# A transformer layer on eight cores: each engine's order by slots in attention, three shared score and transpose banks, stage 0 reordered

### What does this kernel compute?

```python
x = x + attn(layernorm(x))     # x: (8, 2048, 2048) f32, one sequence a core
x = x + ffn(layernorm(x))
# attn: H=16 query heads, HKV=4 key/value heads, HD=128, rank-16 additions
q = rope(rmsnorm(x @ Wq + x @ q_A @ q_B)) * q_gain
k = rope(rmsnorm(x @ Wk + x @ k_A @ k_B));  v = x @ Wv + x @ v_A @ v_B
y = softmax(causal(q k^T * HD**-0.5)) v     # 4 query heads share a k, v head
vn = v / max(norm(v), 1e-12)
y = y - sum(y * vn) * vn
out = y @ Wproj + y @ p_A @ p_B
# ffn: the three weights are rounded to {-1, 0, 1} * mean(|W|), d_expert = 8192
out = (silu(x @ wu.T) * (x @ wg.T)) @ wd.T
```

### Which lines change?

Stage 0: the loads of a tile are issued one tile ahead, the layer norm of tile k is cut in steps that are issued between the matmuls of unit k-2, and the transposes of unit k-3 stand behind all matmuls of unit k-2 and no longer behind its first nine. Attention: the bank of the transposes becomes a third bank of `sps`, and scores, unit transposes and y transposes take the three banks in turn. A unit's aftermath and a query tile's normalization are cut in steps of one engine, which wait in queues; a slot issues at most one step from each queue, and a bank's eviction one slot after its transposes. The first half of a query tile's normalization reads PSUM at the end of its slot, the second half comes in a later one. A slot may issue two products with v. In the last group, where no units are left, the ring gets a fourth bank and y a second place. Sums of absolute values are taken where an engine has no step due, 216 and no longer 234 of them in the first three groups. The unit matmuls begin in slot 5 of a group and no longer in slot 10.

```diff
-            def unit_post(g, t, bq, bk, q_tok, k_tok):
...
+            def unit_sq_q(g, t):           # ACT: square of q
+            def unit_sq_k(g, t):           # ACT: square of k, v; copy of v
+            def unit_ss(g, t):             # DVE: sums
+            def unit_ln(g, t):             # ACT: Ln, Exp
+            def unit_qk(g, t):             # DVE: gains; frees the gps banks
+            def unit_rot(g, t):            # POOL: rotary turn, copy of v
+            def unit_transpose(g, t, i, free):   # PE, into bank i
+            def unit_evict(g, t, i):       # DVE: to qT, kT
...
-            S = tensor(frs, nc.psum_tensor, "sps", [128, 1024], F32)
+            S = tensor(frs, nc.psum_tensor, "sps", [128, 1536], F32)
             Y = tensor(frs, nc.psum_tensor, "yps", [128, 1024], F32)
-            TB = tensor(frs, nc.psum_tensor, "tps", [128, 512], F32)
+            TB = S[:, 1024:1536]
...
             for k in range(NT + 3):
-                if k < NT:
-                    ln_tok[k] = ln_tile(k)
+                if k + 1 < NT:
+                    ln_load(k + 1)
...
                 if 1 <= k <= NT:
                     ev_tok[k - 1] = ln_transpose(k - 1, ln_tok[k - 1])
+                if k < NT:
+                    rs = ln_rstd(ln_stats(k))
...
+                    while next(mms):
+                        pass
+                    unit_sq_q(0, t)
+                if k < NT:
+                    ln_shift(rs)
+                    ln_tok[k] = ln_norm(k)
                 if 1 <= k <= NT:
                     ln_lowrank(k - 1, ev_tok[k - 1])
+                if t is not None:
+                    while next(mms):
+                        pass
+                    unit_sq_k(0, t)
+                if k >= 3:
+                    unit_transpose(0, TO[k - 3], 2, t_free)
+                    t_free = unit_evict(0, TO[k - 3], 2)
+                if t is not None:
+                    unit_ss(0, t)
+                    unit_ln(0, t)
+                    unit_qk(0, t)
+                    unit_rot(0, t)
...
-            W_LATE = 10
+            ABS_A = 216
+            W_LATE = 5
...
+                def place_unit(g, t):
+                    i = turn()
+                    unit_transpose(g, t, i, r_free[i])
+                    def evict():
+                        r_free[i] = unit_evict(g, t, i)
+                    next_slot.append(evict)
+                def unit_steps(g, t, part):
+                    def do_qk(n):
+                        unit_qk(g, t)
+                        if (g, t) == (HKV - 1, TO[-1]):
+                            ring.insert(0, 3)
...
+                        for_pool.append((n + 1, do_rot))
+                    def do_rot(n):
+                        unit_rot(g, t)
+                        for_bank.append((n + 3, lambda m: place_unit(g, t)))
+                    def do_ln(n):
+                        unit_ln(g, t)
+                        for_dve.insert(0, (n + 1, do_qk))
...
+                    while next_slot:
+                        next_slot.pop(0)()
                     if n < NPAIR:
                         scores(n)
+                    if n >= bank_slot and due(for_bank, n):
+                        bank_slot = n + 2
...
                     if n < NPAIR:
                         soft(n)
-                    if n >= LAG and n - LAG < NPAIR:
-                        weigh(n - LAG)
+                    due(for_pool, n)
+                    ends = []
+                    for _ in range(2):
+                        if n_av < NPAIR and n_av <= n - LAG:
+                            if pairs[n_av][3] and n - n_av < NP_ - 1 and n < y_slot[y_place()]:
+                                break
+                            ends.append(weigh(n_av, n))
+                            n_av += 1
...
+                    if not due(for_act, n) and lag > 0 and (g < HKV - 1 or lag > 2):
+                        abs_sum("scalar", *pw_args)
...
+                    step = due(for_dve, n)
+                    if not step and half_done:
+                        half_done.pop()(n)
+                        step = True
+                    if lag > 0 and (not step or lag > 3):
+                        abs_sum("vector", *pw_args)
...
+                    for fn in ends:
+                        if fn:
+                            fn()
```

More of the change, by code:

```diff
@@ L192, in abs_piece, with abs_sum @@
                 ld = dma("sync", sems[s], slots[s], src)
[L193 to L209, removed]
+                pend.append((slots[s], col, ld, s))
+            def abs_sum(eng, slots, sems, frees):
+                buf, col, ld, s = pend.pop(0)
+                wait(eng, ld)
+                if eng == "scalar":
+                    frees[s] = op("scalar", lambda e: e.activation(
+                        buf, buf, AF.Abs, accum_out=pacc[:, col:col + 1]))
+                else:
+                    frees[s] = op("vector", lambda e: e.tensor_reduce(
+                        pacc[:, col:col + 1], buf, AX.X, ALU.add, apply_absolute_value=True))
+                abs_load(slots, sems, frees)
             frs = ExitStack()
@@ L380, in unit_mms @@
                         wait("tensor", xnT_tok[t], w_tok[g, c])
-                        op("tensor", lambda e, out=out, dt=dt, w=w, ts=ts, lo=lo, hi=hi: e.matmul(
+                        op("tensor", lambda e, out=out, dt=dt, w=w, lo=lo, hi=hi: e.matmul(
                             out, slabA[:, dt, ts], w[:, dt % 2, lo:hi],
                             start=(dt == 0), stop=False), inc=False)
-                    yield
+                        yield 2 - part
                     wait("tensor", xat_tok[t], bm_tok[g])
-                    tok = op("tensor", lambda e, out=out, g=g, ts=ts, lo=lo, hi=hi: e.matmul(
+                    unit_tok[g, t, part] = op("tensor", lambda e, out=out, lo=lo, hi=hi: e.matmul(
                         out, xat[:, ts], bm[g % 2][:, lo:hi], start=False, stop=True))
[L388 to L397, removed]
-            def unit_post(g, t, bq, bk, q_tok, k_tok):
-                nonlocal sq_free, rab_free, lss_free, mq_free
-                s = TO.index(t) % 2
+                    if part == 1 and t == TO[-1]:
+                        tok = unit_tok[g, t, 1]
+                        gemm_end[g] = tok
+                        for c in range(8):
+                            w_free[(8 * g + c) % NCH] = tok
+                        bm_free[g % 2] = tok
+                    yield 0
+                    yield 2 - part
+            def unit_sq_q(g, t):
+                bq, bk = unit_banks(g, t)
+                wait("scalar", unit_tok[g, t, 0], sq_free)
+                op("scalar", lambda e: e.activation(sq[:, 0:512], G[:, bq * 512:(bq + 1) * 512],
+                                                    AF.Square))
+            def unit_sq_k(g, t):
+                bq, bk = unit_banks(g, t)
                 vt = (g * NT + TO.index(t)) % NV
@@ L429, in unit_post @@
                 lss_free = wv_tok[g, t]
-                wait("vector", a, mq_read[0])
+            def unit_ln(g, t):
+                wait("scalar", sq_free, mq_free)
+                a = op("scalar", lambda e: e.activation(lss[:, 0:5], ss[:, 0:5], AF.Ln,
+                                                        bias=epsc[:, 1:2], scale=1.0))
+                wait("scalar", a)
+                unit_ready[g, t] = op("scalar", lambda e: e.activation(
+                    lss[:, 0:5], lss[:, 0:5], AF.Exp, bias=0.0, scale=-0.5))
+            def unit_qk(g, t):
+                nonlocal mq_free
+                s = TO.index(t) % 2
+                bq, bk = unit_banks(g, t)
+                gq = G[:, bq * 512:(bq + 1) * 512].rearrange("p (h c) -> p h c", h=4)
+                gk = G[:, bk * 512:bk * 512 + 256]
+                wait("vector", unit_ready[g, t], mq_read[0])
                 m = op("vector", lambda e: e.tensor_tensor(
@@ L433, in unit_post @@
                 mq_free = m
-                wait("vector", m, k_tok, qn_free[s], qb_free[s])
+                wait("vector", m, unit_tok[g, t, 1], qn_free[s], qb_free[s])
                 bc = mq[:, 0:4].unsqueeze(2).to_broadcast([128, 4, 64])
@@ L441, in unit_post @@
                     qb[s][:, 0:4, 64:128], gq[:, :, 64:128], bc, ALU.mult))
-                wait("vector", vfd)
+                wait("vector", vf_tok[g, t])
                 qbd = op("vector", lambda e: e.tensor_scalar(qb[s][:, 4, 64:128], gk[:, 64:128],
@@ L445, in unit_post @@
                 g_free[bk] = mq_read[0] = qbd
+                unit_ready[g, t] = qnd, qbd
+            def unit_rot(g, t):
+                nonlocal rab_free
+                s = TO.index(t) % 2
+                vt = (g * NT + TO.index(t)) % NV
+                qnd, qbd = unit_ready[g, t]
                 cb = cos[:, t:t + 1, :].unsqueeze(1).to_broadcast([128, 5, 2, 32])
@@ L503, in ln_tile, with ln_halves, ln_stats @@
                     ld = dma("sync", "xs1", xs1b, xb[rows, 1024:2048])
-                    halves = [xs[1], xs1b]
```

(165 more changed lines are left out.)

150 lines of the change are left out of this document (83 added, 67 removed).

### Where does the old version spend its time?

How to read it: one execution, slowest core, us unless ns; L and a number is a source line. 1 busy time by engine, 2 the same in 40 slices (tenths; PEclk the granted TensorE clock), 3 DMA queues, 4 the chain that set the end, 5 groups by cost and what they waited for, 6 DMA issues and landing times.

```text
span 4177.7 us, 52454 instructions; the slowest of 8 cores (4165.3 to 4177.7 us)
## 1 busy us (share of the span) xinstructions
PE 3753.4 (90%) x19072; PEld 1811.4 (43%) x19448; DVE 1828.6 (44%) x2979; ACT 974.5 (23%) x1730; POOL 534.5 (13%) x708
## 2 busy tenths in 40 slices
PE   5757767777679989999999999999999999999999
PEld 3434434444433334444444444444444444444444
DVE  3435666666433553333443333443333444333343
ACT  3325656556631124441000011000100000000000
POOL 2222232223124430000000000000000000000000
PEclk8779989899789999999999999999999999999999
DMA  5326665656734447773562221553222364222264
GB/s 124 89 62 188 180 187 174 192 167 184 183 134 141 126 166 263 271 272 131 220 234 73 79 81 71 197 221 136 72 80 76 136 234 179 81 71 81 82 230 161
DMA packets 124095, 629.69 MB, mean 151 GB/s; under 512 B 13264, under 2 KB 13584, under 8 KB 73152
## 3 DMA queue, kind: packets, MB, share of 16 engines
q1 hardware_dynamic: 96960, 469.80, 33.0%
q0 software_dynamic: 26880, 156.48, 12.1%
HBM read 555.61 MB, written 92.27 MB: 155 GB/s over the span
## 4 chain that ended last, share of the span: by engine, by line
PE 76%; DVE 10%; issue 4%; DMA 4%; ACT 3%; POOL 1%; DVEq 0%; ACTq 0%; SPq 0%; POOLq 0%
PE accps L1121 63%; PE accps L925 4%; PE gps L381 4%; DVE junk L734 2%; DMA pw<-W_up 2%; DMA pw<-W_gate 2%; PE yps L707 1%; PE sps L677 1%; DVE ss L416 1%; DVE t L727 1%; DVE yb L743 1%; DVE pacc L208 1%; ACT pring L689 1%; DVE slabB L1004 1%; PE tps L554 1%
## 5 line engine op out<-in xcount | busy, mean ns | idle before, releaser
L1121 PE MATMUL accps<-slabB,xreg 128*128 128x512 bf16 x8028 | 1764.8, 380 | 23.4 <-DVE slabB L1004 14.8
L1121 PEld LDWEIGHTS accps<-slabB,xreg 128*128 128x128 bf16 x8192 | 802.5, 98 | 985.5 <-issue 22.5
L1121 PE MATMUL accps<-slabA,xreg 128*128 128x512 bf16 x4014 | 880.4, 379 | 4.3
L1134 ACT ACTIVATE xreg<-accps,scl 128x512 f32<-128x512 f32 x256 | 175.5, 687 | 2060.7 <-PE accps L1121 2060.7
L1121 PEld LDWEIGHTS accps<-slabA,xreg 128*128 128x128 bf16 x4096 | 400.8, 98 | 483.3
L1089 DVE TENSOR_SCALAR xreg<-xreg,scl 128x2048 bf16<-128x2048 f32 x192 | 246.3, 1283 | 595.8 <-PE accps L1121 584.6
L381 PE MATMUL gps<-wq,slabA 128*128 128x256 bf16 (+1 forms) x2026 | 459.0, 356 | 13.4 <-ACT pring L689 5.7
L1092 DVE SCALAR_TENSOR_TENSOR xreg<-xreg,scl 128x2048 bf16<-128x2048 f32 x192 | 453.2, 2360 | 20.7 <-DVE xreg L1089 0.9
L1138 DVE TENSOR_TENSOR slabA<-xreg,accps 128x512 bf16<-128x512 f32 x256 | 175.3, 686 | 522.2 <-PE accps L1121 522.2
L1148 DVE SCALAR_TENSOR_TENSOR xreg<-accps,scl,xreg 128x512 f32<-128x512 f32 x256 | 192.0, 750 | 470.8 <-PE accps L1121 470.8
L689 ACT ACTIVATE pring<-sps 128x512 bf16<-128x512 f32 x544 | 312.2, 593 | 168.5 <-PE sps L677 137.8
(11 more groups left out here) (145 smaller groups left out, 1965.3 us busy)
## 6 DMA issues: line engine op xcount, KB each, us to landing
xreg<-W_down SPq DMA_DIRECT2D x128, 1024.0 KB, 7.9
pw<-W_up SPq DMA_DIRECT2D x128, 512.0 KB, 5.1
pw<-W_gate SPq DMA_DIRECT2D x128, 512.0 KB, 5.1
xreg<-W_up SPq DMA_DIRECT2D x64, 1024.0 KB, 5.1
xreg<-W_gate SPq DMA_DIRECT2D x64, 1024.0 KB, 4.8
xreg<-acc_scr POOLq DMA_DIRECT2D x64, 1024.0 KB, 7.4
acc_scr<-xreg POOLq DMA_DIRECT2D x48, 1024.0 KB, 5.3
outT<-xreg POOLq DMA_DIRECT2D x16, 1024.0 KB, 5.3
```

Of the source, the lines that this page charges most:

```text
L1121: pan_tok[k][tc] = op("tensor", lambda e, tc=tc, dt=dt, mov=mov: e.matmul(bank(st_ + tc), tern[s][:, dt * 128:(dt + 1) * 128], mov, start= ...
L1134: evict[k][tc] = op("scalar", lambda e, tc=tc, cs=cs: e.activation(silu[:, cs], bank(st_ + tc), AF.Silu, scale=scl[:, 1:2]))
```

### What were the times without the change?

| what | value |
|---|---|
| time, median of 3 runs | 4198.53 us (4179.66 to 4301.87) |
| profiled execution | 4179.52 us |
| its span | 4177.7 us (cores: 4165.3 to 4177.7) |
| mean granted TensorE clock | 0.953 to 0.958 |
| busy: PE, DVE, ACT, POOL | 90%, 44%, 23%, 13% of the span |
| the chain that ended last | PE 76%, DVE 10%, issue 4%, DMA 4%, ACT 3% |

### What was expected?

The prediction took in-order TensorE, and the short chains on other engines it waits for, as the bound in stage 0 and attention. 4180 - 100 - 40 - 20 + 10 = 4030 us, expected between 3950 and 4130.

### Did it help?

Run time went down by 2.7%.

| what | before | after |
|---|---|---|
| time, median of four runs | 4190.09 us | 4080.89 us |
| ratio after to before, 95% interval | | 0.9732 (0.9671 to 0.9793) |
| profiled execution | 4179.52 us | 4076.21 us |
| its span (cores) | 4177.7 us (4165.3 to 4177.7) | 4074.6 us (4042.5 to 4074.6) |
| chain that ended last: PE, DVE | 76%, 10% | 81%, 10% |

The kernel is faster by 2.7%. Executions in which the cores of a die ran at a lower granted clock than the others are left out of the ratio but not of the medians; in the profiled execution after, cores 6 and 7 still ran part of the projection at 0.80 to 0.85 (1300 to 1500 us, core 0 0.92 to 0.96), so stages are compared on core 0, whose span went from 4177.7 to 4051.7 us.

What follows compares the result with a forecast made beforehand.

Steps and rivals of the forecast that it cites:

- Stage 0: In stage 0, TensorE's 65.3 us wait for the rotary turn would be mostly covered behind a unit's matmuls, gaining 40 us.
- Clock: In the emptiest stretches, at granted clock 0.74 to 0.76, slow matmuls would gain something like 20 us when gaps close.
- Attention's waits: In attention, TensorE's four waits, together 192 us, would be about half taken back: 100 us.
- The third bank: In attention, three shared banks, with one-engine steps and a later y read, would aim at all four waits; no separate size.
- 10 us given back for the stream of weight pieces: Weight pieces, still with three buffers, must pass in less time: 10 us added back to the forecast.
- The way to slower: In attention, scores waiting 3.3 us at each of 48 unit and 64 y transposes: 370 us added, about 4290 us; slower: 0.08.

### Why was the prediction right, and where its sum was off?

The direction, the range and the bound of the kernel were right: TensorE, working in order, stood behind short chains, and the change took many of those waits away. The measured ratio is 0.9732 (0.9671 to 0.9793), some 110 us, where 150 us were forecast; on core 0, which is used for the stages, the span is 126 us shorter. Main cause of the gain: TensorE no longer stands in its order behind work that other engines have not finished, by two reorderings. The new order of stage 0 gave 74 us (with the old order put back alone, stage 0 ended at 285 instead of 214 us and the span of core 0 grew by 70 us). The cutting of a unit's aftermath into steps is what the 76 us of attention's first three groups hang on (issued at once again, with all else of the change in place, they took 752 us and, with the sums shared evenly, 763 us, instead of 670 us; 746 us before). That the steps would give as much without the rest of the change is not shown.

- **Stage 0: 40 us forecast, from a wait of 65.3 us for the rotary turn.** That wait fell to 7.1 us, and the idle time of TensorE there by 47 us, close to the forecast. What was missed is that the same 1,125 matmuls then took 148 us instead of 175 us, while the granted clock rose from 0.81 to 0.92 (with the old order put back, 177 us at 0.81 again).
- **Clock: 20 us forecast for matmuls that ran slowly.** The busy time of the same matmuls fell by 27 us in stage 0 and 18 us in the first three groups: 45 us. Busy time multiplied by clock stayed at 501 us in the three groups; in stage 0 it went from 142 to 136 us, so a few of the 27 us may have another cause. TensorE's clock was at one of two levels, and what a wait costs includes the matmuls at the lower one behind it: after the 16.78 us wait that ended at 948 us a scores matmul took 0.63 us, before it 0.38 us, and 0.38 us again only from 967 us on, with another wait of 9.85 us between (granted clock 0.50 from 948.2 to 952.6 us and from 962.5 to 967 us, 0.98 from 967 to 970 us). The Trainium skill (TensorE: Matmul & The Clock Gate, part 1, "What's actually happening") says that the clock knows only 1.2 and 2.4 GHz and that idleness puts it to the lower; the trace agrees, with 0.63 against 0.38 us.
- **Attention's waits: half of 192 us forecast, 100 us.** The wait of scores for the exponential (67.4 us) fell to 4.6 us and that for the y banks (68.3 us) to 15.8 us. But 100 us less 10 us for the weight pieces was too much for attention as a whole: without the clock it won 58 us of idle time in three groups and lost 27 us in the fourth. In part the waits moved, which the forecast did not foresee: the y transposes, which were to wait less, waited 109 us for their input over attention, 35 us before. The third bank, named beside the steps as a reason, counts for little: with two banks for scores and one for transposes the three groups took 674 us instead of 668 us on one core, and 2 to 3 us less on two others.
- **The step that failed: 10 us given back for the stream of weight pieces.** The change leaves 40 sums of absolute values to the last group, not 22, and they ran on VectorE alone, where before 10 of the 21 seen in this group ran on ScalarE. There the pieces' loads go beside 16 loads of projection weights and took a median of 18.3 us to land between 909 and 950 us, about as long as in the kernel before (17.9 us). VectorE stands up to 9.5 us before a piece that has not landed (37.6 us in all, 6.7 us before), the normalization of the next query tile stands behind it in the same order, and TensorE stands at the y transposes, 16.8 us the longest time. The group took 177 us instead of 154 us. With no pieces left in it, it took 148 us, so the pieces cost 29 us in this group alone; with loads of an eighth of the size and all sums kept, 160 us.
- **The way to slower**, a score that waits 3.3 us for its bank at each of 112 transposes, did not come: in the first three groups scores waited 4.6 us in all for the exponential and for no eviction.

The Trainium skill (PSUM — Partial Sum Buffer, "Engine vs sequencer instructions") calls VectorE's and ScalarE's queues strict FIFO and has matmuls start in program order. The trace agrees: the reciprocal at 943.93 us followed the sum that had waited for its load, and TensorE did nothing from 931 to 948 us but wait for one set of transposes.

Left open: with no pieces in the last group the first three grew by 32 us, so the sums have a price wherever they go; whether the old share of 22, or ScalarE taking half of the 40, would be better was not run. Nor were the parts of the stage 0 order run apart.

### What carries over to other kernels?

When an engine that works in order stands idle, first ask what stands in front of the ready work, on this engine and on the one that it waits for: in stage 0, transposes moved behind the work that covers their chain, together with a layer norm in steps and earlier loads, gave 74 us, and cutting a chain into steps was what 76 us in attention hung on, with no matmul less. Background work that is fitted into the gaps is work in the same order: put a sum behind a load that may be late, and everything after it is late too, so keep it out of a stretch where other large loads run, or off the engine that feeds the critical one. The second half of this advice was not run here. Judge a rearrangement by stage, since the whole hid a stage that lost 23 us.

### What did the runs show of the hardware that was not expected?

Of some 150 us that the better stages won, 45 us were busy time of the same matmuls, which went faster as the granted clock rose from 0.81 to 0.92 and from 0.90 to 0.93. And how long a piece takes to land depends on what else is loading, more than on the mean rate: a 512 KB piece took a median of 4.6 to 4.8 us from issue to landing in the first three groups, at 188 GB/s, and 18.3 us between 909 and 950 us, at 195 GB/s but beside the projection loads. So loads an eighth as large changed the time of the first three groups by 6 us (670 to 664 us) and that of the last group by 17 us (177 to 160 us).
